# Attention: where ScalarE's and VectorE's once-per-tile work stands, and both exponentials ahead of ScalarE's copy

**Trace summary.** One profiled execution on the slowest core, in us unless ns is written; L12 is line 12 of the kernel. 1 busy time (PEld: TensorE's weight loads), 2 busy tenths in 40 slices (PEclk: granted clock), 3 DMA queues, 4 the chain that ended last, 5 costly groups with the idle time before them and its releaser, 6 DMA issues.

```text
span 753.2 us, 16672 instructions
## 1 busy us (share of the span) xinstructions
PE 632.8 (84%) x4871; PEld 484.9 (64%) x4872; DVE 507.5 (67%) x981; ACT 421.9 (56%) x886; POOL 334.5 (44%) x396
## 2 busy tenths in 40 slices
PE   2499999948537999999999926898889888779997
PEld 2388888835436788777877713656666666556775
DVE  8545555317774888888888857777777777654653
ACT  4133333313655877778777726777767767643320
POOL 4422222048256777777777625453535341232200
PEclk9999999977856999999999978999999999998999
DMA  6156666539583332323223243545344431000112
GB/s 225 56 163 215 221 218 200 170 72 140 143 323 112 112 97 98 111 88 108 96 99 112 70 137 92 100 76 100 72 98 73 94 70 43 2 1 29 56 57 84
DMA packets 34719, 83.44 MB, mean 111 GB/s; under 512 B 4413, under 2 KB 4413, under 8 KB 33918
## 3 DMA queue, kind: packets, MB, share of 16 engines
q1 hardware_dynamic: 23518, 55.24, 21.6%
q0 software_dynamic: 11168, 27.79, 17.4%
HBM read 59.43 MB, written 23.59 MB: 110 GB/s over the span
## 4 chain that ended last, share of the span: by engine, by line
PE 67%; DVE 10%; issue 8%; ACT 6%; POOL 5%; DMA 3%; ACTq 1%; DVEq 0%; SPq 0%; POOLq 0%
PE bank L1383 39%; PE bank L1589 7%; PE bank L1572 5%; PE bank L1535 4%; PE bank L1558 4%; PE bank L1374 4%; POOL xs L548 3%; ACT prob L819 3%; PE bank L1602 2%; PE bank L1509 1%; POOL id L385 1%; DVE hT_lo L1176 1%; DMA xs<-y_dram,row 1%; DVE st L972 1%; DVE from_e L953 1%
## 5 line engine op out<-in xcount | busy, mean ns | idle before, releaser
L588 POOL TENSOR_TENSOR w_lo<-w,w_hi 128x352 fp32r<-128x352 f32 x117 | 107.3, 946 | 51.4 <-ACT w_hi L756 51.4
L819 ACT ACTIVATE prob<-bank,negm 128x512 f32<-128x512 f32 x128 | 87.9, 688 | 34.6 <-DVE negm L1228 29.7
L1228 DVE TENSOR_REDUCE negm<-bank 128x1 f32<-128x512 f32 x128 | 81.5, 678 | 6.0 <-PE bank L1558 4.7
L1558 PE MATMUL bank<-kraw,xq 64*128 64x512 f32 x256 | 71.5, 632 | 14.0 <-ACT xq L807 14.0
L756 ACT ACTIVATE w_hi<-w 128x704 fp32r x78 | 61.8, 793 | 35.9 <-PE bank L1383 29.9
L548 POOL DMA_INDIRECT xs<-y_dram,row x42 | 66.6, 1585 | 33.6 <-DMA y_dram<-ysb 23.1
L527 POOL TENSOR_SCALAR ve<-mv 128x1 f32<-128x1 f32 x51 | 10.0, 196 | 154.7 <-DVE mv L1223 91.5
L1235 DVE COPY pT<-bank 128x512 f32<-128x512 f32 x64 | 43.9, 687 | 45.1 <-PE bank L1572 44.9
L1572 PEld LDWEIGHTS bank<-ident,prob 64*128 64x128 f32 x1024 | 37.7, 138 | 54.8 <-issue 54.8
L1572 PE MATMUL bank<-ident,prob 64*128 64x64 f32 x1024 | 45.5, 228 | 22.3 <-ACT prob L819 22.3
L1589 PEld LDWEIGHTS bank<-pT,vraw 128*64 128x64 f32 x1024 | 56.1, 137 | 11.4 <-issue 11.4
(11 more groups left out here) (242 smaller groups left out, 1677.9 us busy)
## 6 DMA issues: line engine op xcount, KB each, us to landing
y_dram<-ysb SPq DMA_DIRECT2D x58, 256.0 KB, 2.0
w<-w1T_in SPq DMA_DIRECT2D x8, 704.0 KB, 4.3
craw<-ctxT_in SPq DMA_DIRECT2D x4, 1024.0 KB, 8.2
xs<-x_in SPq DMA_DIRECT2D x8, 512.0 KB, 5.0
xn_dram<-xn SPq DMA_DIRECT2D x4, 1024.0 KB, 5.0
kraw<-ctx_in SPq DMA_DIRECT2D x16, 256.0 KB, 2.5
vraw<-ctxT_in SPq DMA_DIRECT2D x16, 256.0 KB, 2.7
out<-res SPq DMA_DIRECT2D x16, 256.0 KB, 2.0
```

What stands on the lines that cost most here:

```text
L588: pool.tensor_tensor(buf(w1_lo, i, H2), first_weights(e, i), f32(buf(w1_hi, i, H2)), ALU.subtract).then_inc(w1_lo_pool, 1)
L819: sc.activation(prob[:, j * S:(j + 1) * S], score_bank(u, r), ACT.Exp, bias=negm[:, j:j + 1], accum_out=esum[:, i:i + 1]).then_inc(s_exp, 1)
L1228: v.tensor_reduce(negm[:, m % RING:m % RING + 1], score_bank(u, r), X, ALU.max, negate=True).then_inc(s_max, 1)
L1558: pe.matmul(score_bank(u, r), xq[head(r), t.b * D + i * P:t.b * D + (i + 1) * P], kraw[head(r), t.b * D:(t.b + 1) * D], start=True, stop=T ...
```

**Starting point.**

- median of 3 runs: 752.41 us (750.10 to 752.62)
- profiled execution, its own time: 754.94 us
- its span in the trace: 753.2 us
- busy: TensorE, VectorE, ScalarE, GpSimd: 84%, 67%, 56%, 44%
- attention stretch (about 460 to 650 us): granted TensorE clock 1.00
- 530 to 560 us: busy TensorE, VectorE, ScalarE: 26.74, 22.33, 22.27 of 30 us

**Computes.**

```python
def _L1_xattn_ref(q, k, v, gamma):          # q = layernorm(x); k = v = ctx; read as (4, 512, 512)
    h = 8; dq = Dq // h; dv = Dv // h       # 64 each: 4 * 8 heads, 512 x 512 scores per head
    qh = q.reshape(B, h, dq, Lq); kh = k.reshape(B, h, dq, Lk); vh = v.reshape(B, h, dv, Lk)
    qk = jnp.einsum('bhdq,bhdl->bhql', qh, kh) * scale
    sm = jax.nn.softmax(qk, axis=-1)
    ret = jnp.einsum('bhql,bhdl->bhdq', sm, vh)
    return gamma * ret.reshape(B, Dv, Lq)
x = x + jnp.tanh(g_xattn[1]) * _L1_xattn_ref(_layernorm(x), ctx, ctx, gamma)
```

**Change tried.** On ScalarE both exponentials of pair u + 1 come first; then, at the second pair of a tile, the query of the next tile (it stood at the end of the first pair), the copy of the transposed probabilities, and the copy of the factors, which stood ahead of it. On VectorE the statistics of a later tile come ahead of the copy in the second pair, and the product of the tile before moves from behind the copy of the second pair to ahead of the copy of the fourth; for the last tile it stays in the step numbered 1. No instruction is added or removed.

```diff
@@ ScalarE
             def step4(k, u):
                 if there(k, u + 1):
                     exponent(k, u + 1, 0)
+                    exponent(k, u + 1, 1)
+                if u % KT == 1 and there(k, u - KT) and there(k, u + KT):
+                    query(tile(k, u // KT + 1))
+                if there(k, u):
+                    probs(k, u)
                 if u % KT == 1 and there(k, u - 2):
                     factors(tile(k, u // KT - 1))
-                if there(k, u):
-                    probs(k, u)
-                if there(k, u + 1):
-                    exponent(k, u + 1, 1)
-                if u % KT == 0 and there(k, u - KT) and there(k, u + KT):
-                    query(tile(k, u // KT + 1))
@@ VectorE
                     if there(k, u + 1):
                         score_max(k, u + 1, r)
+                if u % KT == 1 and there(k, u) and there(k, u + 8):
+                    query_stats(tile(k, u // KT + 2))
+                if there(k, u - KT) and u % KT == (3 if there(k, u) else 1):
+                    attention(tile(k, u // KT - 1))
                 if there(k, u):
                     probs(k, u)
-                if u % KT == 1 and there(k, u - 2):
-                    attention(tile(k, u // KT - 1))
                 if u % KT == 3 and there(k, u):
                     inverse_sums(tile(k, u // KT))
-                if u % KT == 1 and there(k, u) and there(k, u + 8):
-                    query_stats(tile(k, u // KT + 2))
```

**Forecast.** The prediction took TensorE to bound the attention stretch, waiting only for ScalarE's exponentials; about 15 us gained at even pairs, less 1 us for the query, gave about 14 us: 738 us, range 733 to 745.

**After the run.** The edit saved 0.96% of the run time.

The changed kernel takes 744.73 us (median of 4 runs, 744.27 to 745.68), the kernel before 751.64 us beside it; the ratio is 0.9904 with a 95% interval of 0.9888 to 0.9920. That is 6.9 us less. The profiled execution spans 743.1 us instead of 753.2; the one before was above its median (754.94 us by its own time), so this difference is larger than that of the medians.

A forecast was written before the change was run, and what follows sets the result against it.

The forecast's parts named there:

- ScalarE's second exponential is the wait ahead of even pairs: Attention stretch, 455 to 665 us: TensorE waits 22.3 us in 34 places for exponentials; moving one ahead of the copy removes this.
- ScalarE's idle time inside the stretch of values: The moved exponential was to run in the stretch of values, where ScalarE was said to idle 0.69 us.
- about 15 us could be had from it: Ahead of some 30 even pairs, a gain of about 0.5 us each was estimated, 15 us.
- 0.1 to 0.2 us of waiting ahead of each even pair: TensorE's wait ahead of an even pair's transposes was estimated to shrink on average from 0.65 us to this.
- the two copies of the transposed probabilities end last: Ahead of even pairs: VectorE's copy runs 561.46 to 562.15, so transposes start near 562.35, with 0.2 us for the signal.
- the moved product and statistics let the next maxima start earlier: On VectorE, product and statistics, 0.68 us each, stood between copy and next maxima; moving them lets the maxima start earlier.
- ScalarE's once-per-tile query just fits: Two exponentials, copy and query (0.82 us) fit ScalarE's 4.4 us around factors and values; 1 us deducted for pushed-back copies.
- the odd pairs might wait after the values: Strongest slower case: 0.6 us saved at 31 pairs, 1.0 us lost at 31 others, about 765 us; slower overall given 0.03.

**Why the prediction was right in its direction and about twice too large.**

The measured gain was 6.9 us (751.64 to 744.73 us) where 14 us were forecast (738 us, range 733 to 745); the time lies at the very top of the range. That it lies inside is luck: no term of the forecast stands for the 9.4 us that were lost, and the gain without that loss was 16.5 us, more than forecast.

**The main cause of the outcome.** The change took TensorE's wait for ScalarE's second exponential away, and more than half of what the new order can gain (9.4 of 16.5 us) went to a wait that the change made. VectorE's statistics of a later tile were put ahead of its copy of the transposed probabilities. They need a row gather (a transfer that adds 128 rows from memory to that tile's x) that GpSimd issues only behind the query scale of the tile before, and that scale needs the mean from that earlier tile's statistics. That closes a loop of 11.93 us per tile, in which TensorE has no part: statistics, VectorE's copy, two maxima, copy, mean, GpSimd's scale, two gathers, landing, statistics. The kernel before, at 12.3 us per tile, left it room; the quicker order does not. With the two gathers issued ahead of that scale, and nothing else altered, the changed kernel took 735.35 us, and TensorE's 13.2 us of waits for VectorE's copy fell to 2.0, a tile from 11.95 to 10.98 us. The same edit in the kernel before gave 752.53 us against 751.86: nothing beyond the noise (ratio 1.0003, 95% interval 0.9987 to 1.0018).

**That ScalarE's second exponential is the wait ahead of even pairs, and that it goes when it is put ahead of the copy: right.** The 22.3 us of these waits became 0.6. The 0.69 us that the forecast counted as ScalarE's idle time inside the stretch of values lay behind it, though: the factors' copy ends at 560.72, the values at 560.59, and ScalarE idles until 561.40.

**That about 15 us could be had from it: near, somewhat low, and not from this move alone.** Once the loop was cut the whole change gained 751.86 - 735.35 = 16.5 us; ScalarE's part of it without VectorE's gained nothing (752.49 us). The estimate had left 0.1 to 0.2 us of waiting ahead of each even pair; in the kernel with the gathers ahead most even pairs show none.

**That after the change the two copies of the transposed probabilities end last, with VectorE's where it stood: the step that failed.** The forecast took VectorE's copy at the time at which it ran before (561.46 to 562.15), so that TensorE would wait 0.1 to 0.2 us ahead of an even pair, and the 0.68 us of statistics as work that is merely moved. What the statistics wait for was not asked. In the changed kernel they waited 24.5 us in 12 places, about 2 us each, and the copy behind them left TensorE waiting 0.5 to 1.2 us at each of them, 11.0 us in all. Before, the statistics ran 1.2 us after the copy began, and the gather had landed by then; nothing in the waits of VectorE showed how near it was. The rows that would have told are these two of the trace before, of GpSimd and of VectorE:

```profile
556.16 1.58 POOL L548 DMA_INDIRECT xs<-y_dram,row  x1 [0.30 <-issue]
562.67 0.68 DVE L1216 BATCH_NORM_STATS2 st<-xs 128x6 f32 x1
```

The second gather starts at 556.16 us, and with a median of 5.1 us to landing it is there at about 561.3 us, an estimate. The statistics ran at 562.67 us, with only 1.4 us to spare, while the change brings them forward and is meant to shorten every tile by over a microsecond.

**That the moved product and statistics let the next maxima start earlier, which ScalarE needs: right for the product, a net loss for the statistics.** With ScalarE's new order and VectorE's old one the kernel took 752.49 us, no gain at all, as the product waits for the factors that ScalarE now copies later. With the product moved and the statistics left behind the copy it took 740.26 us. So, with ScalarE's new order, moving the product was worth 12.2 us, and moving the statistics as well cost 4.5 us net. About 1.5 us of that fall at the one early tile: from the scores behind its first transposes to its factors TensorE took 14.6 us in the changed kernel (456.81 to 471.40) and 13.1 with the statistics behind the copy (457.70 to 470.80). In it is the wait of 2.2 us at 463.05, and behind that wait the granted clock was 0.82, a mean of its two levels of 1.2 and 2.4 GHz, instead of 1.00 (465 to 470 us); the four score matmuls there took 2.07 us instead of 1.11. The rest holds the copy put into the loop (about 0.7 us in the turn that was read), the copy made late by the landing, and whatever the earlier maxima gave back; no run divides it. The new order of VectorE without that of ScalarE gave 751.52 us against 752.28: both parts are needed.

**That ScalarE's once-per-tile query just fits, with about 1 us lost where it pushes the copy back: the size agrees, the cause is not shown.** With the gathers ahead, the distance from the second pair's transposes to the third's was 1.57 us in one tile (542.61 to 544.18) and 1.74 us in another (531.52 to 533.26), so 0.17 us; that is so in every second tile, six times between 509 and 622 us, about 1 us in all. In the longer ones ScalarE's copy starts right behind the query, but VectorE's copy, which no query precedes, is as late.

**That the odd pairs might wait after the values, at about 765 us: did not come.** The odd pairs show no wait in the changed kernel's steady tiles. They would have come had the product stayed in its place: with ScalarE's part of the change alone TensorE waited 18.6 us for ScalarE's copy, most of it there, 0.92 us at a time; with the product moved too it was 6.9 us.

TensorE's granted clock had no part in the steady tiles. TensorE's busy time in a fixed window tells the three kernels apart: before, changed, and changed with the gathers ahead (stretch, us, then busy us and count for TensorE, its weight loads, VectorE, ScalarE, GpSimd; granted clock, DMA share, GB/s).

```profile
470.00:620.00 150.00, 134.30 (x1948) 92.03 (x1950) 110.47 (x205) 107.76 (x265) 68.58 (x73) 1.00 0.45 86
```

```profile
470.00:620.00 150.00, 138.55 (x2028) 95.71 (x2026) 115.21 (x214) 112.77 (x279) 67.38 (x72) 1.00 0.45 87
```

```profile
470.00:620.00 150.00, 147.15 (x2158) 102.15 (x2158) 123.95 (x227) 119.56 (x296) 65.92 (x74) 1.00 0.42 85
```

The clock is 1.00 of full speed in all three, the 2.4 GHz level; over the whole executions it is 0.947, 0.949 and 0.949. TensorE idles 15.7 us of 150 before, 11.5 after the change, and 2.9 once the loop is cut.

**What to carry to other kernels.**

Before an instruction is moved ahead of another on an in-order engine, look up what the moved one waits for and how long ago that had come; an idle time of zero in the trace does not say how much room there was, here 1.4 us. When the period of a software pipeline shrinks, every dependency that goes round from one iteration to the next has to fit into the new period, also through engines and transfers that were far from the critical chain: add up one turn of each. The cheap cure is on the issuing side. The Trainium skill's page "DMA: Bandwidth & Descriptors", section "🎯 Rules for kernel authors", advises to issue a transfer early and to wait on its semaphore late, and the swap of two groups of lines on GpSimd that does so was worth 9.4 us here.

**What the runs showed of the hardware that was not expected.**

The gather that adds 128 rows into a tile took 4.9 to 6.6 us from issue to landing (median 5.1) in the changed kernel from 455 to 650 us, while the medians of the plain loads of 256 KB in the same stretch were 2.6 and 2.7 us. GpSimd moreover spent 1.6 us on each gather's own instruction, and 1.92 us passed from the start of the first gather to the start of the second (551.35 to 553.27). So 7.1 us passed from the start of the first to the landing of the second, well over half of the loop, while the DMA engines were busy only 45% of the time. The first of the pair belongs to a later tile; it delays the second only by standing ahead of it on GpSimd.
